# Attention over one row of 512 tokens: the value and sum matmuls of four heads in one segment each

## The diff under test

Only the steps of the eight `mix` jobs in TensorE's list change. Before, they stand at steps 29 (two), 32, 33, 38, 39, 42 and 44, with the scores of other steps between them; after, the four of the first group stand at step 32 and the four of the second at step 43.

```diff
 PE_JOBS = [(-20, "x", 0), (-17, "qk", 0), (-17, "qk", 1), (-15, "qk", 2), (-10, "qk", 3), (11, "max", 0),
-           (13, "v", 0), (16, "v", 1), (21, "max", 1), (29, "mix", 0), (29, "mix", 1), (32, "mix", 2),
-           (33, "mix", 3), (38, "mix", 4), (39, "mix", 5), (42, "mix", 6), (44, "mix", 7), (47, "y", 0),
+           (13, "v", 0), (16, "v", 1), (21, "max", 1), (32, "mix", 0), (32, "mix", 1), (32, "mix", 2),
+           (32, "mix", 3), (43, "mix", 4), (43, "mix", 5), (43, "mix", 6), (43, "mix", 7), (47, "y", 0),
            (54, "ft", 0), (57, "fo", 0)]
```

## What the kernel has to compute

```python
h = tanh(concat(emb1[x // 128], emb2[x % 128]) @ W.T + b)        # 32 x 512 x 64
z = layernorm(h)
q, k, v = z @ Wq, z @ Wk, z @ Wv                                  # 8 heads x 32
wei = softmax(where(causal, q @ k.T / sqrt(32) + slope * (s - t), -inf))
h = h + (wei @ v) @ Wo + bo
h = h + layernorm(h) @ weight.T + bias
```

## Where the time went without the edit

| engine | busy us | share of the span |
|---|---|---|
| TensorE, matmul | 876.0 | 92% |
| TensorE, weight load | 625.3 | 66% |
| VectorE | 755.7 | 79% |
| ScalarE | 698.6 | 73% |
| GpSimd | 694.1 | 73% |

### Its profile

One profiled execution on the slowest core, in us unless ns is written; L12 is line 12 of the kernel. 1 busy time (PEld: TensorE's weight loads), 2 busy tenths in 40 slices (PEclk: granted clock), 3 DMA queues, 4 the chain that ended last, 5 costly groups with the idle time before them and its releaser, 6 DMA issues.

```text
span 953.3 us, 23717 instructions
## 1 busy us (share of the span) xinstructions
PE 876.0 (92%) x7495; PEld 625.3 (66%) x7495; DVE 755.7 (79%) x3072; ACT 698.6 (73%) x1540; POOL 694.1 (73%) x839
## 2 busy tenths in 40 slices
PE   3768999999999999999999999999999999999984
PEld 2656666666766666666676666666667676676653
DVE  4437888888888888888888888888888888888752
ACT  3334787777887887777788788777778878877663
POOL 7000887878878787787887878778787887778840
PEclk9875999999999999999999999999999999999987
DMA  5655455555556555555455655556555565555300
GB/s 165 249 112 134 110 122 118 135 129 129 118 119 141 134 124 117 118 137 135 113 125 122 141 128 129 118 117 140 135 116 117 127 141 126 121 121 123 74 7 12
DMA packets 84804, 116.76 MB, mean 122 GB/s; under 512 B 30852, under 2 KB 34500, under 8 KB 83908
## 3 DMA queue, kind: packets, MB, share of 16 engines
q1 hardware_dynamic: 84680, 115.25, 51.5%
HBM read 9.09 MB, written 4.26 MB: 14 GB/s over the span
## 4 chain that ended last, share of the span: by engine, by line
PE 76%; DVE 7%; ACT 7%; issue 6%; DMA 2%; SPq 2%; DVEq 0%; ACTq 0%
PE m_bank L895 18%; PE o_bank L930 16%; PE s_bank L913 15%; PE b_bank L996 6%; PE l_bank L943 6%; DVE unused L718 3%; PE a_bank L975 3%; PE b_bank L1015 3%; PE m_bank L876 2%; ACT inv_sum L578 2%; ACT log_sum L570 2%; ACT probs L530 2%; PE a_bank L964 2%; PE a_bank L965 2%; DVE nm_parts L729 1%
## 5 line engine op out<-in xcount | busy, mean ns | idle before, releaser
L718 DVE CUSTOM_DVE_ANT_0 unused<-m_bank,causal 128x512 bf16<-128x512 f32 (+3 forms) x1024 | 456.5, 484 | 97.4 <-PE m_bank L895 87.2
L530 ACT ACTIVATE probs<-s_bank 128x512 f32<-128x512 f32 x640 | 370.4, 597 | 87.0 <-PE s_bank L913 86.5
L456 POOL TENSOR_SCALAR_AFFINE_SELECT probs<-probs 128x640 f32<-128x640 f32 (+2 forms) x384 | 173.8, 485 | 205.2 <-ACT probs L530 204.9
L895 PE MATMUL m_bank<-stack 98*128 98x512 f32 (+3 forms) x1024 | 306.3, 361 | 15.2 <-DVE row_max L718 8.8
L913 PE MATMUL s_bank<-stack 100*128 100x512 f32 (+3 forms) x1024 | 273.3, 329 | 21.9 <-ACT probs L530 21.8
L895 PEld LDWEIGHTS m_bank<-stack 98*128 98x128 f32 x1024 | 177.1, 193 | 154.2 <-issue 101.3
L337 POOL TENSOR_TENSOR tail<-probs 128x768 f32<-128x768 f32 x124 | 227.6, 1836 | 10.3
L913 PEld LDWEIGHTS s_bank<-stack 100*128 100x128 f32 x1024 | 185.7, 192 | 45.4 <-issue 28.9
L930 PE MATMUL o_bank<-probs,values 128*32 128x512 f32 (+3 forms) x2048 | 190.7, 445 | 2.4 <-DVE mixed L761 2.4
L340 POOL TENSOR_TENSOR tail<-tail,probs 128x512 f32<-128x512 f32 x124 | 159.3, 1285 | 9.7
L343 POOL TENSOR_TENSOR tail<-tail,probs 128x256 f32<-128x256 f32 x124 | 90.9, 733 | 9.7
(11 more groups left out here) (104 smaller groups left out, 1112.7 us busy)
## 6 DMA issues: line engine op xcount, KB each, us to landing
stack<-nat SPq DMA_DIRECT2D x768, 128.0 KB, 2.3
stack<-codes_scratch SPq DMA_DIRECT2D x3, 2048.0 KB, 9.1
out_dram<-out_sb SPq DMA_DIRECT2D x32, 128.0 KB, 2.3
probs<-codes_scratch SPq DMA_DIRECT2D x4, 256.0 KB, 5.9
probs<-codes_scratch SPq DMA_DIRECT2D x1, 1024.0 KB, 10.8
stack<-nm_rows SPq DMA_DIRECT2D x64, 16.0 KB
probs<-in_L_attn_Wq_dram SPq DMA_DIRECT2D x2, 64.0 KB, 4.4
probs<-in_L_attn_Wk_dram SPq DMA_DIRECT2D x2, 64.0 KB, 3.9
```

The lines of the kernel that those rows point to most:

```text
L456: ins = pool.affine_select(out=part, in_=part, compare_op=ALU.is_ge, fill=0.0, base=0, pattern=[[0, width], [1, P]], channel_multiplier=-1)
L530: act.activation(probs[:, g, half, k, :], s_bank[idx % 2][:], ACT.Exp).then_inc(exp_done, 1)
L718: ins = dve.tensor_tensor_reduce(out=unused[:, r % 2, col:col + extent * P], in0=src[:, col:col + extent * P], in1=causal[:, SEQ - extent ...
L895: ins = pe.matmul(dst[:, col:col + extent * P], st[0:ALIBI_ROWS, 0, head, diag:diag + P], st[0:ALIBI_ROWS, 1, head, 0:extent * P], start=T ...
```

## A guess before measuring

TensorE was taken to set the pace, with matmuls covering 25.69 of 26.51 us a row. Saving 1.0 us a row less 0.2 to 0.3 us of new waits leaves about 0.8 us, 26 us in all: 930 us, range 917 to 947.

## Measured

Run time went up by 12.1%.

The changed kernel takes 1071.68 us (1067.05 to 1073.87, four runs) against 955.35 us (952.71 to 956.74): the ratio is 1.1215, with a 95% interval of 1.1188 to 1.1241. It is 12% slower. The forecast was 930 us, between 917 and 947 us.

The account below looks back on a forecast made before the run.

Parts of the forecast that it names:

- Each passage between 128x128 and 128x32 weights costs 0.2 us: On TensorE: 0.09 us going in, at least 0.10 us going out; five segments fewer save 1.0 us a row.
- All of it lies on the path that sets the end: TensorE sets the pace, matmuls covering 25.69 of 26.51 us a row, so the whole 1.0 us a row counts.
- VectorE has 3.9 us a row to spare: During 3.1 us segments VectorE idles, mostly within its slack; 0.2 to 0.3 us a row of new waits expected.
- The strongest way to a slower kernel: Two starved stretches cost VectorE 1.5 us each; row grows about 0.4 us, time near 968 us; chance of slower 0.08.

## Afterwards

### Why the prediction was wrong

The change made the kernel 12% slower (955.4 to 1071.7 us) because the value matmuls had been the work that TensorE did while it would otherwise have waited for VectorE and ScalarE. Gathered into two segments they left two holes of about 1 us in each row, and in most rows TensorE's clock fell to 1.2 GHz behind one of the holes. With each segment cut in half where it stood, the holes stayed and the kernel took 1051.0 us; with halves of the same lengths, one of each group moved back into its hole, it took 958.2 us.

1. *Each passage between 128x128 and 128x32 weights costs 0.2 us, five fewer save 1 us a row.* The price was right. (The weights of the score matmuls are 98x128 and 100x128, all 128 columns wide.) The pieces took 6.99 us a row before, up to the score matmul behind each, and the two segments take 6.31 us; with five passages in at 0.09 us the saving is 1.1 us. The Trainium skill, page "TensorEngine Tiling (Array Packing)", section "Key Properties", says that changing the tiling mode drains TensorE; the trace agrees in that each segment costs 0.09 us going in and 0.14 us coming out, and no line of it shows a drain as such.

2. *All of it lies on the path that sets the end, since TensorE is busy for 25.7 of 26.5 us.* This failed. A TensorE that is busy nearly all the time in the old order is not proof that it would be in another order: it was busy because independent matmuls stood exactly where it had to wait. Unused matmuls ahead of the two waits, about 1.8 us a row, cost nothing and even made the changed kernel faster (1071.7 to 1026.4 us).

3. *VectorE has 3.9 us a row to spare, so only 0.2 to 0.3 us of new waits.* This is the step that set the wrong sign. At the full clock a row takes 28.8 us, 2.3 us more than before; with the 1.1 us saved, 3.4 us of new delay. The idle time that shows is 3.0 us a row instead of 0.8 (mainly 0.98 us behind the output projection, 1.07 us ahead of the transposes, 0.4 us ahead of the projection, 0.2 us at a score bank). The rest, about 1.3 us, does not show as idle time; in it weight loads wait 0.7 us for ScalarE's exponential and 0.3 us for VectorE's `xs`, which they did not before. Slack summed over a row does not help, because VectorE and ScalarE work in order and TensorE has only two score banks to run ahead with: behind the projection VectorE first takes the residual and its statistics, 1.0 us, and the bank that TensorE needs is read only after that.

4. *The strongest way to a slower kernel: the long segments starve VectorE, 968 us.* As it is worded the sum does not hold: two stretches at 1.5 us less the 1.0 us saved make 2.0 us a row, about 1020 us, and not 0.4 us. The starving is real (VectorE idled 2.3 and 2.8 us in two segments, ScalarE 1.8 and 2.0 us), but the empty places matter more, as the times with half segments show. With only the first two value jobs of the second group moved back ahead of the transposes, the wait there went from 1.07 us to nothing, the other stayed at 0.98 us, and the time was 1013.5 us in one run.

5. *The clock was not in the sum at all.* In the steady stretch it was granted in full before (1.00), and at 0.93 on average after, with score matmuls and projections nearly twice as far apart behind a wait. Unused matmuls in the two waits give it back: every steady row at 1.00, and about 45 of the 116 us lost. The mean row agrees: 30.27 us less 28.82 us, times 32, is 46 us. The other 71 us or so are the waits themselves, less what the passages saved.

What stays open: even with value jobs back in the two long waits, three passages fewer than before brought no gain (958.2 us, a ratio of 1.005). Small waits for ScalarE and VectorE took the place of the passages; which of the remaining moves causes them was not tried.

### What to carry to other kernels

On an engine that is nearly always busy, ask of every operation that is to be moved what the engine would do in the place it leaves: look there for results that are just being made by another engine, and price the hole, not only the passages saved. Slack has to be counted between two dependent steps and with the buffers there are, not over a period. Where TensorE would get new holes, a fall of its clock can cost more on top: here about 45 us beside 71 us.

### What the runs showed of the hardware

TensorE's clock fell to half behind waits of about 1 us in a stream that was otherwise dense: in 23 and in 18 of 27 rows in two kernels with two such waits a row, and in 5 of 27 in a kernel with one, behind the output projection. The kernel before kept it at 1.00 with a wait of 0.64 us in every row. Matmuls whose result nobody reads, put into the waits, kept it at 1.00 in all steady rows and made the program 45 us faster.
